# A vision transformer block: reciprocal root on ScalarE, tile 0 behind four chunks, K ahead of the sums

### What is the reference?

```python
out = concatenate([cls, einsum('bnd,ed->bne', patches, W) + b], axis=1) + pos_embed
def _layernorm(x, eps=1e-05):
    return (x - mean(x)) / sqrt(var(x) + eps)
# attention: 16 heads of 64, the mask keeps keys up to the query
attn_scores = where(tril, einsum('bpih,bqih->bipq', q, k) / 8, -100000.0)
z = einsum('bpih,biqp->bqih', v, softmax(attn_scores))
# feed-forward: Wq = clip(round(W / (mean(abs(W)) + EPS)), -1, 1)
out = einsum('bsf,df->bsd', relu(einsum('bsd,fd->bsf', x, Wq1) + b1), Wq2) + b2
h = out_of_embedding
h = h + attention(_layernorm(h))
h = h + feed_forward(_layernorm(h))
```

### What was edited?

ScalarE's reciprocal root (of the absolute value) takes the place of GpSimd's power in both norms, with one extra call on a column of ones ahead of the second norm. EARLY goes from 3 to 4. Tile 0 is normalised by VectorE straight from PSUM, no longer by ScalarE. The orders of the first norm and of the values products are rewritten on every engine, with other PSUM banks for the values. In the attention loop, K is moved in front of the sums on VectorE for pairs 2 to 7; six products of projection 2 stand in front of the second scores; the sign weights' steps go to later places; GpSimd splits pair 3's weights ahead of the differences. Near the end, one tile's last product moves one place ahead.

```diff
-EARLY = 3
+EARLY = 4
...
-        V_BANK = [(B[5], B[2], B[3], B[4])[n % 4] for n in range(2 * NT)]
-        TOTAL = B[0][:, 40:42]
+        V_BANK = [B[n] for n in (5, 0, 1, 2, 3, 4, 5, 2, 3, 4)]
+        TOTAL = B[5][:, 0:2]
...
-            def inverse_root(i, rs):
-                pool.wait_ge(ve_ready, i + 1)
-                t = i % NT
-                n = TILES[t][1]
-                pool.tensor_tensor(rs[0:n, t:t + 1], ve[0:n, t:t + 1], power[0:n, :], ALU.pow).then_inc(pow_done, 1)
-
-            inverse_root(0, rs0)
-            inverse_root(1, rs0)
+            values_weights_lo(0, 1)
             values_weights_lo(1, 0)
-            inverse_root(2, rs0)
-            values_weights_lo(1, 1)
-            inverse_root(3, rs0)
-            inverse_root(4, rs0)
...
+                if j == 0:
+                    pool.wait_ge(ld_wqk, 16)
+                if j == 1:
+                    split_pair(j + 2, j % 2)
                 for h in range(2):
                     differences(j, h)
-                if j < PAIRS - 2:
-                    if j == 0:
-                        pool.wait_ge(ld_wqk, 16)
+                if j < PAIRS - 2 and j != 1:
                     split_pair(j + 2, j % 2)
...
-            for i in range(NT):
-                inverse_root(NT + i, rs1)
...
+            def inverse_root(i, rs):
+
+                act.wait_ge(ve_ready, i + 1)
+                t = i % NT
+                n = TILES[t][1]
+                act.activation(rs[0:n, t:t + 1], ve[0:n, t:t + 1], ACT.Abs_reciprocal_sqrt).then_inc(pow_done, 1)
...
-            for k in range(1, KP):
+            for k in range(1, KP - 1):
                 inputs_hi(k, 0, XWC)
+            inputs_hi(KP - 1, 0, PIECE)
+            inputs_hi(KP - 1, PIECE, XWC)
...
-            for k in range(KD):
+            def values_weights_hi(k):
                 act.wait_ge(ld_wv[k], 16)
                 act.activation(wv_hi[:, k, :], wv_sb[:, k, :], ACT.Copy).then_inc(wvh_done, 1)
+
+            values_weights_hi(0)
             embedded(0)
+            inverse_root(0, rs0)
             embedded(1)
-            normalised0(0)
+            inverse_root(1, rs0)
+            values_weights_hi(1)
             transposed_hi(act, 0)
-            embedded(2)
             normalised0(1)
             transposed_hi(act, 1)
+            embedded(2)
+            inverse_root(2, rs0)
+            values_out(0)
+            values_out(1)
+            normalised0(2)
             embedded(3)
-            normalised0(2)
-            values_out(0)
+            inverse_root(3, rs0)
+            transposed_hi(act, 2)
             embedded(4)
-            transposed_hi(act, 2)
+            inverse_root(4, rs0)
+            values_out(2)
             normalised0(3)
-            values_out(1)
             normalised0(4)
-            values_out(2)
             transposed_hi(act, 3)
...
+                if (j, c) == (2, 0):
+                    act.wait_ge(s_done, 4)
                 act.activation(QT[:, c * HALF:(c + 1) * HALF], J_BANK[c][:, 0:HALF], ACT.Identity,
                                bias=cols_of(0, j)).then_inc(q_ready, 1)
...
+            act.activation(late[:, 0:1], ones[:, 0:1], ACT.Abs_reciprocal_sqrt).then_inc(root_table, 1)
+            inverse_root(NT, rs1)
+            inverse_root(NT + 1, rs1)
             transposed_hi(act, NT)
             transposed_hi(act, NT + 1)
+            inverse_root(NT + 2, rs1)
...
+                    if c == 0 and f < 2:
+                        inverse_root(NT + 3 + f, rs1)
...
-                if i < NT:
+                if i == 0:
+                    dve.wait_ge(h_ready, 1)
+                    dve.tensor_scalar(xn[0:n, t, :], B[0][0:n, 0:DIM], mv[0:n, t, 0:1], w,
+                                      ALU.subtract, ALU.mult).then_inc(xn_first, 1)
+                elif i < NT:
...
             together(variance0(0))
+            together(variance0(1), refine0(0))
+            together(refine0(1))
+            transposed_lo(0)
             values_weights_lo(0, 0)
-            together(variance0(1), refine0(0))
-            values_weights_lo(0, 1)
             together(variance0(2))
-            transposed_lo(0)
-            together(refine0(1))
-            together(refine0(2), variance0(3))
             transposed_lo(1)
-            together(variance0(4), refine0(3))
+            values_weights_lo(1, 1)
+            together(variance0(3), refine0(2))
+            together(variance0(4))
+            transposed_lo(2)
+            together(refine0(3))
             together(refine0(4))
-            transposed_lo(2)
-            sum_of_magnitudes(0)
             transposed_lo(3)
             transposed_lo(4)
+            sum_of_magnitudes(0)
             for h in range(2):
-                dve.wait_ge(h_ready, h + 1)
+                dve.wait_ge(v_ready, h + 2)
                 dve.memset(S_BANK[h][:, :], 0.0).then_inc(zeros_ready, 1)
-            sum_of_magnitudes(1)
...
             keys(0, 0)
             keys(0, 1)
-            dve.wait_ge(total_done, 1)
-            dve.tensor_scalar(gate[:, 0:2], TOTAL, 1.0 / (DIM * FF), EPS,
-                              ALU.mult, ALU.add).then_inc(gam_done, 1)
-            dve.wait_ge(gam_done, 1)
-            dve.tensor_scalar(gate[:, 2:4], gate[:, 0:2], -0.5, None, ALU.mult).then_inc(gate_done, 1)
-            dve.wait_ge(gate_done, 1)
-            dve.tensor_scalar(gate[:, 0:2], gate[:, 0:2], 0.5, None, ALU.mult).then_inc(gate_ready, 1)
-            dve.wait_ge(gate_ready, 1)
+            sum_of_magnitudes(1)
+
+            def gates():
+                dve.wait_ge(total_done, 1)
+                dve.tensor_scalar(gate[:, 0:2], TOTAL, 1.0 / (DIM * FF), EPS,
+                                  ALU.mult, ALU.add).then_inc(gam_done, 1)
+                dve.wait_ge(gam_done, 1)
+                dve.tensor_scalar(gate[:, 2:4], gate[:, 0:2], -0.5, None, ALU.mult).then_inc(gate_done, 1)
+                dve.wait_ge(gate_done, 1)
+                dve.tensor_scalar(gate[:, 0:2], gate[:, 0:2], 0.5, None, ALU.mult).then_inc(gate_ready, 1)
+                dve.wait_ge(gate_ready, 1)
 
...
                 for h in range(2):
+                    if 0 < j < PAIRS - 1:
+                        keys(j + 1, h)
                     sums(j, h)
                     inverse_sums(j, h)
-                    if 0 < j < PAIRS - 1:
-                        keys(j + 1, h)
                 if j == 0:
                     keys(1, 0)
                     keys(1, 1)
-                if j != 1 and j < 6:
+                    gates()
+                if 2 <= j < 7:
                     next(signs)
-            for j in (PAIRS - 2, PAIRS - 1):
-                attended_lo(j, 0)
-                attended_lo(j, 1)
+            attended_lo(PAIRS - 2, 0)
+            attended_lo(PAIRS - 2, 1)
+            for _ in signs:
+                pass
+            attended_lo(PAIRS - 1, 0)
+            attended_lo(PAIRS - 1, 1)
...
-            passes = values(0)
-            some(passes, 6)
+            finish(values(0, (0, 1), (0,)))
             transposes(1)
-            finish(passes)
+            finish(values(0, (0, 1), (1,)))
+            finish(values(0, (2,)))
             pe.wait_ge(xn_ready, 2)
             passes = values(1)
+            some(passes, 6)
             transposes(2)
             finish(passes)
             pe.wait_ge(xn_ready, 3)
-            transposes(3)
             passes = values(2)
             some(passes, 6)
+            transposes(3)
+            some(passes, 3)
             transposes(4)
...
             for j in range(PAIRS - 1):
+                passes = projection(j + 1)
+                if j == 1:
+                    for _ in range(6):
+                        next(passes)
                 scores(j)
                 if j == 0:
                     finish(values(4))
-                passes = projection(j + 1)
-                for _ in range(12):
+                    pe.wait_ge(abs_done, 2)
+                    pe.wait_ge(v_ready, 7)
+                    mm(TOTAL, ones[:, :], absum[:, :], start=True, stop=True).then_inc(total_done, 1)
+                for _ in range(6 if j == 1 else 12):
                     next(passes)
...
-                    (FT - 2, 2), (FT - 2, 3), (FT - 1, 2), (FT - 2, 4), (FT - 1, 3), (FT - 1, 4)]
+                    (FT - 2, 2), (FT - 2, 3), (FT - 1, 2), (FT - 1, 3), (FT - 2, 4), (FT - 1, 4)]
```

More of the change, by code:

```diff
@@ L148, in vit_block @@
         ones = sb("ones", [128, 128])
-        power = sb("power", [128, 1])
         wqk_hi = [sb(f"wqk_hi{n}", [128, KD * 256], F32R) for n in range(2)]
@@ L210, in vit_block @@
         pow_done, nt_a, rstd_ready = sem("pow_done"), sem("nt_a"), sem("rstd_ready")
-        shift_ready, xn_done, xn_late = sem("shift_ready"), sem("xn_done"), sem("xn_late")
+        shift_ready, xn_first, xn_done, xn_late = sem("shift_ready"), sem("xn_first"), sem("xn_done"), sem("xn_late")
         xt_done = sem("xt_done")
@@ L234, in vit_block @@
```

(103 more changed lines are left out.)

### What did one profiled run look like?

One profiled execution on the slowest core, in us unless ns is written; L12 is line 12 of the kernel. 1 busy time (PEld: TensorE's weight loads), 2 busy tenths in 40 slices (PEclk: granted clock), 3 DMA queues, 4 the chain that ended last, 5 costly groups with the idle time before them and its releaser, 6 DMA issues.

```text
span 120.2 us, 4218 instructions
## 1 busy us (share of the span) xinstructions
PE 114.8 (95%) x1735; PEld 106.2 (88%) x1735; DVE 85.8 (71%) x215; ACT 64.0 (53%) x141; POOL 68.6 (57%) x97
## 2 busy tenths in 40 slices
PE   6989999999999999999999999999999999999990
PEld 6768997789877899999999999999999998999990
DVE  0649987879895898779797979777037898215382
ACT  4368845965035435566666665555230138986740
POOL 6100177399208839799999999646001147899000
PEclk9999999999999999999999999999999999999999
DMA  3899999984556530000000000000000000000014
GB/s 120 262 384 408 423 426 427 421 298 91 121 147 130 134 109 0 5 0 5 5 0 5 5 0 5 5 0 8 0 5 0 0 5 0 0 0 0 5 44 158
DMA packets 3946, 12.52 MB, mean 104 GB/s; under 512 B 914, under 2 KB 1545, under 8 KB 3416
## 3 DMA queue, kind: packets, MB, share of 16 engines
q1 hardware_dynamic: 3730, 11.78, 27.6%
q10 hardware_dynamic: 198, 0.47, 2.0%
HBM read 9.21 MB, written 0.61 MB: 82 GB/s over the span
## 4 chain that ended last, share of the span: by engine, by line
PE 86%; DMA 7%; SPq 2%; DVE 1%; issue 1%; ACT 1%; DVEq 0%
PE bank L942 23%; PE bank L1021 12%; PE bank L857 12%; PE bank L1080 8%; PE bank L1000 7%; PE bank L1065 7%; DMA xw_sb<-in_xw 7%; PE bank L984 5%; PE bank L970 5%; PE bank L823 4%; PE bank L835 2%; SPq L255 2%; ACT xw_hi L441 1%; PE bank L896 1%; DVE xw_lo L577 0%
## 5 line engine op out<-in xcount | busy, mean ns | idle before, releaser
L315 POOL TENSOR_TENSOR rs<-ve,power 128x1 f32<-128x1 f32 (+1 forms) x10 | 6.2, 621 | 27.1 <-DVE ve L607 27.1
L942 PE MATMUL bank<-xn_hi,wqk_hi 128*128 128x296 f32 x64 | 20.4, 319 | 0.0
L942 PE MATMUL bank<-xn_lo,wqk_hi 128*128 128x296 f32 x64 | 19.1, 299 | 0.0
L942 PE MATMUL bank<-xn_hi,wqk_lo 128*128 128x296 f32 x64 | 19.1, 299 | 0.0
L354 POOL TENSOR_TENSOR SM<-SM,top 128x296 f32<-128x296 f32 x16 | 12.0, 770 | 10.5 <-DVE top L733 10.5
L479 ACT ACTIVATE qk<-bank,cols 128x296 f32<-128x296 f32 x16 | 8.1, 508 | 10.5 <-PE bank L942 10.5
L359 POOL TENSOR_TENSOR probs<-probs,rinv 128x296 f32<-128x296 f32 x16 | 12.6, 806 | 1.6 <-DVE rinv L744 1.6
L942 PEld LDWEIGHTS bank<-xn_hi,wqk_hi 128*128 128x128 f32 x64 | 12.0, 188 | 0.6
L857 PE MATMUL bank<-wv_split,xn_hi 128*128 128x512 f32 (+1 forms) x40 | 12.5, 407 | 0.0
L942 PEld LDWEIGHTS bank<-xn_lo,wqk_hi 128*128 128x128 f32 x64 | 12.1, 189 | 0.1
L942 PEld LDWEIGHTS bank<-xn_hi,wqk_lo 128*128 128x128 f32 x64 | 12.0, 188 | 0.0
(11 more groups left out here) (90 smaller groups left out, 330.2 us busy)
## 6 DMA issues: line engine op xcount, KB each, us to landing
xw_sb<-in_xw SPq DMA_DIRECT2D x6, 424.0 KB, 6.3
w_sb<-in_w SPq DMA_DIRECT2D x2, 1024.0 KB, 10.9
wqk_sb<-in_wqk SPq DMA_DIRECT2D x1, 1536.0 KB, 15.3
Vc<-Vt SPq DMA_DIRECT2D x11, 128.0 KB
wv_sb<-in_wv SPq DMA_DIRECT2D x2, 512.0 KB, 7.0
wo_sb<-in_wo SPq DMA_DIRECT2D x1, 1024.0 KB, 18.0
wqk_sb<-in_wqk SPq DMA_DIRECT2D x1, 512.0 KB, 8.1
out<-late SPq DMA_DIRECT2D x4, 128.0 KB, 1.7
```

What stands on the lines that cost most here:

```text
L942: last = mm(J_BANK[half][:, 0:HALF], a[:, w], b[:, k, tok], start=(m == 0), stop=(m == len(terms) - 1))
```

### How fast was the old version?

| | |
|---|---|
| time, median of 3 runs | 121.92 us (121.7 to 122.21) |
| profiled execution, its own time | 122.2 us |
| its span in the trace | 120.2 us |
| TensorE (PE) busy | 114.8 us, 95% of the span |
| VectorE (DVE) busy | 85.8 us, 71% |
| GpSimd (POOL) busy | 68.6 us, 57% |
| ScalarE (ACT) busy | 64.0 us, 53% |
| granted TensorE clock, mean | 0.999 |

### What was expected?

TensorE, almost without gaps, was taken to set the end, so only its idle time counts. Terms: -0.46 + 0.56 + 1.28 - 0.54 - 0.3 - 0.2 = +0.3 us, so 122.2 us, range 121.0 to 123.3.

### Faster or slower?

Run time went up by 2.3%.

The kernel took 124.55 us (median of 4 runs, 124.33 to 124.73) against 121.81 us before: the ratio is 1.0228, with a 95% interval of 1.0181 to 1.0276. That is 2.74 us slower, outside the range that was given.

A forecast was written before the change was run, and what follows sets the result against it.

The forecast's parts named there:

- TensorE sets the end: From its first product on the last chunk to its last sum, TensorE runs almost without a gap; only its idle time matters.
- The first norm: Up to values(0): the embedding's gain of 0.46 us is lost again, and small waits later add perhaps 0.1 us.
- The first exponential: Behind the last values evictions: one table load delays queries(1, 0), and nearly all its 1.28 us becomes TensorE idle time.
- The wait for K: Ahead of the second scores: 0.54 us on the chain goes, as six products of the next projection stand in front.
- K ahead of the sums at later scores: Later scores in the attention loop: moving K ahead of the sums may give back 0.3 us more.
- a load that falls into idle time: Alternative case: the table load falls into idle time of ScalarE instead, and the kernel takes 121.0 us.
- The end: Last part of the kernel: a later store order gains 0.2 us, called a guess.
- The third load: Table load ahead of the second norm: started early and should be hidden; no cost counted.

### Why was the prediction wrong?

The main cause of the slowdown is two loads of ScalarE's function tables, each of 1.28 us, which the reciprocal root forces and which stood where TensorE had to wait for ScalarE: one inside tile 0's norm, one ahead of the first exponential. With both tables loaded at idle moments instead, the changed kernel took 122.23 us in place of 124.55 us, 0.35 us over before. With one useless root at the start of the old kernel, so that only the exponential's load was added, that kernel took 122.78 us against 121.88 us.

A second cause is two pauses of TensorE in the attention loop, which no semaphore ended. In the profiled execution they made the loop some 1.6 us longer. They stayed when the loads were moved, and gains of the new orders paid for most of them.

So two steps of the forecast failed, both costs that it put at nothing: a table load in the first norm, and idle time of TensorE inside the loop. It forecast +0.3 us and measured +2.74 us. That TensorE sets the end, and that only its idle time counts, held: it was busy for 115.1 us against 114.8. The stretches of the profiled executions, one by one:

- **The first norm: the mechanism failed, and the number was luck.** The forecast took it that the load at the start would serve the roots, counted one more before the loop, and expected late statistics and the values weights on ScalarE to take back what the fourth early chunk gains, +0.10 us in all. The trace shows a second load there, at 14.29, and a wait of 0.89 us for tile 0; its variance was not late (14.25 us against 14.41). With the root's table loaded first, that wait is gone. With both tables early, projection 0 began at 26.93 us against 27.78 us before. Part of these 0.85 us is an earlier arrival of the inputs: the old kernel with only a root added at its start, the same orders, began it at 27.32 us. So the new order gains some 0.4 to 0.85 us here. The measured +0.18 came close to the forecast only since the load took what the order had gained.
- **The first exponential: right in mechanism.** The forecast put nearly the whole 1.28 us of this load on the path and took off 0.54 us for the wait for K, +0.74 us together; from projection 0 to the first weighted sums the kernel became 0.82 us slower (19.82 against 19.00 us). In the changed kernel the load itself cost less than was said: with it moved into idle time TensorE's wait went from 0.97 to 0.17 us and the stretch took 19.04 us. In the old kernel with the load added, TensorE's wait was 1.21 us and the stretch took 20.27 us.
- **The wait for K: gone as said, but too large in the sum.** The 0.54 us were a step of VectorE on the chain; TensorE itself was idle for 0.29 us. With both tables out of the way it waited 0.17 us for queries instead, and the stretch took 19.01 us, as in the old kernel: nothing was gained. With the late load in both, the new order took 19.82 us and the old one 20.27 us, 0.45 us less.
- **K ahead of the sums at later scores: right.** The next two pairs took 11.86 us against 12.12, 0.26 us less, where 0.3 was said.
- **The missing term: two pauses in the loop.** The two pairs behind those took 13.52 us against 11.88. The two pauses of 0.62 and 0.55 us account for this: the first product after each comes 0.7 to 0.8 us later than its usual spacing, and the pipeline then fills again. It is the largest single difference between the two profiles. For a load that falls into idle time the forecast named 121.0 us; with both loads in idle time 122.23 us was measured, and the pauses stood in that kernel too.
- **The end: nothing was gained where -0.2 us was guessed for the store order.** From those pairs to the last product it is 46.73 us against 46.64, and from there to the end of the span 2.80 against 2.78. Two waits are new there, 0.31 us for a pair's weights and 0.19 us for a normalised tile in the second norm. No run changes the store order alone. The third load was hidden, as said.

What the pauses are is argued, not shown. They stand exactly 256 recorded instructions of TensorE apart, in the middle of runs that no semaphore holds; each ended 1.3 to 1.5 us after the end of a 16 KB transfer in the instruction queue; and with 16 instructions added at the start the first moved 16 instructions earlier in the program. That fits a wait for instructions. The Trainium skill, "Runtime: NRT & Kernel Launch", section "Instruction fetch mechanics", says that an engine's instruction memory is refilled in 16 KB blocks of 256 instructions, and calls the cost mostly hidden. The trace agrees on the blocks; here, if it is this, it was not hidden. Against it stands that the pause got shorter with 16 added instructions (0.34 us), where the shorter run of instructions ahead of it should have made it longer, that none was left with 32, and that the old kernel passed about the same place in the count 1.45 us after such a transfer without a pause. Executions with 32 added instructions also differed by up to 5.2 us, which nothing here explains.

### What carries over to other kernels?

When a function moves to ScalarE, ask which table it needs, where each switch of tables falls, and what waits behind it on that engine: the root took 0.20 us in place of a power of 0.94 us (0.55 us for the later tiles), but brought two loads of 1.28 us into the path. Don't assume what the load at the start brings; look for every table load in the timeline. A call on one column that nothing uses, placed in idle time ahead of need, moves a load off the path (here two such calls turned 124.55 us into 122.23 us). And read the price of a wait from the idle time of the engine that sets the end (0.29 us for K), not from the length of another engine's step on the chain (0.54 us).

### What did the runs show of the hardware that was not expected?

- The load at the start came for the first function called, a copy, and the first root brought a load of its own: the changed kernel had loads at 0.80, 14.29, 38.71 and 91.69 us, all of 1.28 us. With a root as ScalarE's first call, they stood at 0.80, 37.99 and 90.46 us.
- The three later loads overlapped nothing on ScalarE: each began 0.01 to 0.02 us after the activation ahead of it, and the next activation began 0.01 to 0.02 us after the load.
- TensorE paused for 0.3 to 0.7 us in the middle of a run of products with no semaphore, and with 16 instructions added ahead the first pause stood 16 instructions earlier in the program. The changed kernel with both tables loaded early and 32 more instructions of TensorE at the start ran in 122.14 us once, in the profiled execution, and in 126.6 to 127.3 us three times.
